# Another place for the even chunks' split operands in a graph layer with a soft mixture of 128 experts

## The chip, the core and the metric

The kernel runs on one core of a Trainium2 chip. The core has a matrix engine (PE, TensorE), a vector engine (DVE), a scalar engine (ACT), a general engine (POOL, GpSimd) and queues for DMAs; each engine takes its instructions in their order, and they wait for one another through semaphores. The metric is the device time of one execution in microseconds, as the median of several runs.

## What is computed

```python
# x: 1354 x 256, adj: 1354 x 1354 (0 or 1), value_weight: 128 x 256 x 256
x = x + relu(concat(xn @ W_self + b_self, agg @ W_nb + b_nb) @ W_comb + b_comb)
#   xn = layernorm(x), agg = (adj > 0) @ xn / max(deg, 1)
distances = norm(layernorm(x)[:, None, :] - positions)        # to 128 positions
attn = softmax(scales / (distances + 0.1), axis=-1)           # 1354 x 128
out = einsum('btn,btd,nde->bte', attn, x2, value_weight)      # x2 = layernorm(x)
x = x + out @ out_W.T + out_b
```

The einsum is nearly all of the work: for each of the 128 experts n, the 1354 x 256 tokens are multiplied by a 256 x 256 matrix, each row of the product is weighted by its attn value, and all are summed.

## The kernel before

The 1354 tokens make 11 tiles of up to 128 rows. Three tiles (0 to 2, the "plain" ones) are multiplied directly; the other eight make four sets (q = 0 to 3) of two tiles, which a scheme with 7 block products in place of 8 multiplies together. The experts come in 64 chunks of 2. All products of the einsum are in a split form: an operand is cut into a high part, which the matrix engine's float32r type holds exactly, and a low part, the rest, and each product is three matmuls (high by high, high by low, low by high). One chunk on PE is 4 sets of 21 matmuls of 256 columns (lines 1247 to 1249) and 3 plain tiles of 6 matmuls of 512 columns (lines 1228 to 1230), 102 in all. The scheduling is written out by hand: each engine's block is a program of its own, in the order of its lines.

For each chunk the weights go through these steps, which are what the change touches:

- SP loads the raw weights into `v_raw[c % 2]` (line 348), when `v_made` says that the chunk before the last has been split.
- POOL mixes them into `v_mix` with four subtractions (`mix_experts`, lines 398 to 401, for the first chunks; lines 509 to 516 in the loop), which also wait for `v_made` of the chunk before.
- ACT copies the raw and the mixed blocks into the high part (`high_raw`, line 589, and `high_mix`, line 593).
- POOL subtracts the high part from the raw and mixed blocks and writes the low part (`low_raw`, line 406, and `low_mix`, line 414). The second raises `v_made`, for which PE waits before it starts the chunk.

Even chunks use index 0 of `v_hi` and `v_lo`, the tensors `v_hi0` and `v_lo0`; odd chunks use index 1, which lies in `w12` (the folded weights of the first layer, no longer wanted by then) and in `y_lo`. In the trace's names these are `v_hi`, `v_lo`, `w` and `y_lo`. The high part of chunk 2 therefore waits until PE has read chunk 0's for the last time.

Before the loop lies a ramp, which runs while the attention weights are still made: eight set products in the order `RAMP` (set, chunk): (0,0), (1,0), (0,1), (1,1), (2,0), (3,0), (2,1), (3,1), here called ramp sets 0 to 7, with the plain products of chunks 0 and 1 between them. Then comes chunk 2, the first of the loop. For each set product DVE adds the two tiles' blocks, weighted by attn, to the sums with four instructions (line 969 where a sum begins, else 970). PE writes a set's first block when DVE has done the set before the last (`set_added`), and its last block when DVE has done three of the four instructions of the set just before (`set_rear`). A plain product is scaled by ACT (line 720, two instructions each) and then added by POOL (line 418). POOL also adds the output bias to the residual of each tile (`residual`, line 446); the eight early ones run in the ramp, four behind the third set's tokens and four behind the mixing of chunk 2. `low_tokens` (line 435) makes the low part of a set's mixed tokens.

`y_hi` is the moving operand of the neighbour aggregates (line 1278) and `maskT`, the turned adjacency mask, their stationary one. Both are last read by the aggregates of the last tile (`agg` reaches 11).

Of the kernel before, what the change touches and what calls it, by code (L numbers as in the profile page):

```python
# [21 lines left out]
F32 = mybir.dt.float32  # L22
# [3 lines left out]
ALU = mybir.AluOpType  # L26
ACT = mybir.ActivationFunctionType

P = 128
# [34 lines left out]
def gnn_ffn(nc, x, adj, W_self, b_self, W_nb, b_nb, W_comb, b_comb,  # L64
# [22 lines left out]
    with ctx:  # L87
# [72 lines left out]
        v_hi = [v_hi0[:], w12.rearrange("p s k (b n c) -> p (s k b) n c", n=PAIR, c=P)]  # L160
        v_lo = [v_lo0[:], flat(y_lo)[:, 0:16 * P].rearrange("p (b n c) -> p b n c", b=8, n=PAIR)]
# [196 lines left out]
        def _(pool):  # L358
# [44 lines left out]
            def low_raw(b, parts=1):  # L403
                for n in range(parts):
                    e = slice(n * PAIR // parts, (n + 1) * PAIR // parts)
                    nc.gpsimd.tensor_tensor(v_lo[b][:, 0:4, e].rearrange("p j n c -> p n j c"),  # L406
                                            v_raw[:, b, e].rearrange("p n (j c) -> p n j c", j=4),
                                            v_hi[b][:, 0:4, e].bitcast(F32).rearrange("p j n c -> p n j c"),
                                            ALU.subtract)

            def low_mix(b, parts=1):
                for n in range(parts):
                    at, hi = slice(n * 4 // parts, (n + 1) * 4 // parts), slice(4 + n * 4 // parts, 4 + (n + 1) * 4 // parts)
                    last = nc.gpsimd.tensor_tensor(v_lo[b][:, hi], v_mix[:, at], v_hi[b][:, hi].bitcast(F32), ALU.subtract)  # L414
                last.then_inc(v_made, 1)
# [36 lines left out]
            low_raw(0)  # L452
# [3 lines left out]
            low_mix(0)  # L456
            pool.wait_ge(rest_in, 16 * REST_LOADS)
            for s in range(TILES):
                r = rows(s)
                if 1 <= s < LAST:  # L460
                    low_turned(s - 1)
                if s in (6, 8):
                    low_tokens((s - 6) // 2)
                if s in (5, 7, 9):
                    mix_tokens((s - 5) // 2)
                if s == 8:
                    pool.wait_ge(v_in[1], 16)
                    mix_experts(1)
                pool.wait_ge(scale2, s + 1)
                nc.gpsimd.tensor_scalar(z_norm[0:r, s:s + 1], mv[0:r, s, 1:2], rstd[0:r, s:s + 1], rstd[0:r, s:s + 1],  # L470
                                        ALU.mult, ALU.mult).then_inc(z_norm_made, 1)


                if s == 9:
                    pool.wait_ge(agg, TILES)
                    pool.wait_ge(inter, 8)
                    pool.wait_ge(v_hi_raw, 2)
                    low_raw(1)
                if s == LAST:
                    pool.wait_ge(v_hi_mix, 2)  # L480
                    low_mix(1)
# [6 lines left out]
            for t in range(EARLY_RESIDUALS // 2):  # L488
                residual(t)
# [8 lines left out]
            low_raw(0)  # L498
            pool.wait_ge(v_hi_mix, 3)
            low_mix(0)  # L500
            for t in range(2):
                pool.wait_ge(plain_scaled, PLAIN + t + 1)
                add_plain(t).then_inc(plain_added, 1)
            base = steps[0]
            with nc.Fori(1, CHUNKS // 2 - 1, engines=[mybir.EngineType.Pool]) as i:
                for b in range(2):
# [16 lines left out]
                    low_raw(1 - b)  # L523
# [15 lines left out]
            low_raw(1)  # L539
# [41 lines left out]
        def _(act):  # L581
# [6 lines left out]
            def high_raw(b):  # L588
                nc.scalar.activation(v_hi[b][:, 0:4].rearrange("p j n c -> p n j c"),  # L589
                                     v_raw[:, b].rearrange("p n (j c) -> p n j c", j=4), ACT.Copy).then_inc(v_hi_raw, 1)  # L590

            def high_mix(b):
                nc.scalar.activation(v_hi[b][:, 4:8], v_mix[:], ACT.Copy).then_inc(v_hi_mix, 1)  # L593
# [45 lines left out]
            for t in range(2, TILES + 2):  # L639
# [89 lines left out]
            for s in range(TILES):  # L729
# [11 lines left out]
                if s < 9:  # L741
# [9 lines left out]
                    if s == 8:  # L751
                        act.wait_ge(v_in[1], 16)
                        act.wait_ge(proj, TILES)
                        high_raw(1)
# [46 lines left out]
            first_plain(2)  # L801

# [7 lines left out]
            act.wait_ge(v_in[0], 32)  # L810
            act.wait_ge(set_done, RAMP.index((3, 0)) + 1)
            high_raw(0)
            act.wait_ge(v_mixed, 3)
            high_mix(0)
# [5 lines left out]
            with nc.Fori(1, CHUNKS // 2 - 1, engines=[mybir.EngineType.Activation]) as i:  # L820
                for b in range(2):
# [6 lines left out]
                    high_raw(1 - b)  # L828
# [13 lines left out]
            for c in (FINAL - 1, FINAL):  # L842
# [4 lines left out]
                if c < FINAL:  # L847
                    act.wait_ge(v_in[1], 8 * CHUNKS)
                    act.wait_ge(set_done, c * SETS)
                    high_raw(1)  # L850
# [259 lines left out]
        def _(pe):  # L1110
# [145 lines left out]
            def first_set():  # L1256
# [4 lines left out]
                set_products(0, 0, None, range(0, 4))  # L1261
                pe.wait_ge(maskT_made, 2 * TILES)
                set_products(0, 0, None, range(4, 7))
# [44 lines left out]

            def ramp_set(n, t=None, b=0):
# [4 lines left out]
                set_products(q, c, n, range(0, 6))  # L1314
                if t is not None:
                    pe.wait_ge(plain_scaled, b * PLAIN + t)
                    plain_products(t, b)
                set_products(q, c, n, range(6, 7))
# [7 lines left out]
            set_products(1, 0, None, (0, 1, 2, 3, 6))  # L1326
            cross_products(9)
            pe.wait_ge(dist2, LAST - 1)
            set_products(1, 0, None, (4, 5)).then_inc(second_done, 1)
# [6 lines left out]
            plain_products(0, 0)  # L1336
# [4 lines left out]
            plain_products(2, 0)  # L1341
# [77 lines left out]
```

## Time and profile before

| | us |
|---|---|
| runs | 1019.84, 1020.13, 1020.68 |
| median | 1020.13 |
| the profiled execution, its own time | 1018.67 |
| its span, first to last instruction | 1016.9 |
| mean granted clock of TensorE | 0.998 |

Times in the trace are counted from the start of the span. A row of the timeline gives the start, the duration, the engine, the line, the operation with output and inputs by name, and in brackets the engine's idle time before it with what ended it. Durations of matmuls overlap: they are pipelined, and the distance from start to start tells the pace.

### The profile page before, as it was taken

What the parts mean: (1) busy time and instruction counts of PE and PEld (TensorE: products, weight loads), DVE (VectorE), ACT (ScalarE), POOL (GpSimd) and SP (SyncE); (2) the same over time, 40 slices, a digit from 0 to 9 for tenths busy, and PEclk for the clock granted to TensorE, in tenths of its full rate; (3) what the DMA queues carried; (4) which work ended last, traced back from release to release, by engine and by line L of the source; (5) the groups of instructions that cost most, each with busy time, mean ns of one, the idle gap of its engine ahead of it and who ended that gap; (6) DMA issues with size and microseconds to landing.
All of it is one profiled execution on the core that took longest, in us unless ns stands there. A gap on an engine that the chain in (4) does not pass through costs nothing.

```text
span 1016.9 us, 20546 instructions
## 1 busy us (share of the span) xinstructions
PE 1001.0 (98%) x7200; PEld 936.6 (92%) x7200; DVE 906.6 (89%) x1271; ACT 358.1 (35%) x756; POOL 772.5 (76%) x672
## 2 busy tenths in 40 slices
PE   8998999999999999999999999999999999999997
PEld 7897899999999999999999999999999999999996
DVE  5888899999999999999999999999999999999996
ACT  3668433333233332333323333233332333323322
POOL 3447788777787777877778777787777877778764
PEclk9999999999999999999999999999999999999999
DMA  7420011111110111111111111110111111111001
GB/s 248 165 66 22 22 41 41 22 40 41 41 41 23 39 41 41 41 24 38 41 41 41 23 39 41 41 41 26 36 41 41 41 25 37 41 41 41 21 1 56
DMA packets 23573, 45.66 MB, mean 45 GB/s; under 512 B 1830, under 2 KB 5306, under 8 KB 23556
## 3 DMA queue, kind: packets, MB, share of 16 engines
q1 hardware_dynamic: 22980, 44.39, 14.6%
q10 hardware_dynamic: 576, 1.05, 0.4%
q8 instruction: 10, 0.16, 0.1%
q14 instruction: 7, 0.06, 0.0%
HBM read 44.05 MB, written 1.39 MB: 45 GB/s over the span
## 4 chain that ended last, share of the span: by engine, by line
PE 91%; DVE 5%; ACT 2%; DMA 1%; issue 1%; SPq 0%; DVEq 0%; ACTq 0%
PE ps L1248 20%; PE ps L1249 20%; PE ps L1247 20%; PE ps L1229 9%; PE ps L1230 9%; PE ps L1228 9%; DMA b_cols<-in_L_gnn_b_nb_dram 1%; DVE attn L1006 1%; PE ps L1385 1%; PE ps L1186 1%; DVE normed L970 1%; PE ps L1188 1%; PE ps L1187 1%; DVE mask L941 1%; ACT attn L707 0%
## 5 line engine op out<-in xcount | busy, mean ns | idle before, releaser
L970 DVE SCALAR_TENSOR_TENSOR skip<-ps,attn_cur,skip 128x640 f32<-128x640 f32 x496 | 404.3, 878 | 38.1 <-PE ps L1249 38.1
L970 DVE SCALAR_TENSOR_TENSOR normed<-ps,attn_cur,normed 128x640 f32<-128x640 f32 x496 | 399.0, 875 | 37.7 <-PE ps L1249 37.7
L720 ACT ACTIVATE adj_sb<-ps,attn_cur 128x256 f32<-128x256 f32 x374 | 157.3, 472 | 599.1 <-PE ps L1230 589.8
L418 POOL TENSOR_TENSOR early<-early,adj_sb 128x512 f32<-128x512 f32 x189 | 233.6, 1236 | 163.3 <-ACT adj_sb L720 163.3
L1247 PE MATMUL ps<-v_hi,t_hi 128*128 128x256 f32 x896 | 252.5, 282 | 3.0 <-ACT attn L682 2.8
L1248 PE MATMUL ps<-y_lo,t_hi 128*128 128x256 f32 x896 | 253.1, 282 | 0.0
L1247 PE MATMUL ps<-w,t_hi 128*128 128x256 f32 x896 | 250.5, 280 | 1.2 <-DVE normed L970 0.5
L1248 PE MATMUL ps<-v_lo,t_hi 128*128 128x256 f32 x896 | 251.5, 281 | 0.0
L1249 PE MATMUL ps<-v_hi,t_lo 128*128 128x256 f32 x896 | 251.5, 281 | 0.0
L1249 PE MATMUL ps<-w,t_lo 128*128 128x256 f32 x896 | 251.4, 281 | 0.0
L1247 PEld LDWEIGHTS ps<-v_hi,t_hi 128*128 128x128 f32 x896 | 168.7, 188 | 9.5 <-ACT attn L682 3.0
L1247 PEld LDWEIGHTS ps<-w,t_hi 128*128 128x128 f32 x896 | 169.9, 190 | 8.0 <-POOL y_lo L414 0.9
L1248 PEld LDWEIGHTS ps<-v_lo,t_hi 128*128 128x128 f32 x896 | 168.8, 188 | 5.8
L1248 PEld LDWEIGHTS ps<-y_lo,t_hi 128*128 128x128 f32 x896 | 168.7, 188 | 5.7
L1249 PEld LDWEIGHTS ps<-v_hi,t_lo 128*128 128x128 f32 x896 | 168.9, 188 | 0.0
L1249 PEld LDWEIGHTS ps<-w,t_lo 128*128 128x128 f32 x896 | 168.5, 188 | 0.0
L406 POOL TENSOR_TENSOR y_lo<-v_raw,w 128x1024 fp32r<-128x1024 f32 x32 | 78.4, 2451 | 1.6 <-issue 1.6
L414 POOL TENSOR_TENSOR v_lo<-v_mix,v_hi 128x1024 fp32r<-128x1024 f32 x32 | 77.0, 2407 | 3.3 <-ACT v_hi L593 3.3
L406 POOL TENSOR_TENSOR v_lo<-v_raw,v_hi 128x1024 fp32r<-128x1024 f32 x32 | 77.0, 2405 | 3.3 <-ACT v_hi L589 3.3
L414 POOL TENSOR_TENSOR y_lo<-v_mix,w 128x1024 fp32r<-128x1024 f32 x32 | 78.8, 2462 | 0.0
L1230 PE MATMUL ps<-v_hi,t_lo 128*128 128x512 f32 x192 | 76.0, 396 | 0.0
L1229 PE MATMUL ps<-v_lo,t_hi 128*128 128x512 f32 x192 | 76.0, 396 | 0.0
(160 smaller groups left out, 1369.5 us busy)
## 6 DMA issues: line engine op xcount, KB each, us to landing
v_raw<-_L_ffn_value_weight_dram SPq DMA_DIRECT2D x64, 512.0 KB, 3.7
adj_sb<-in_adj_dram SPq DMA_DIRECT2D x10, 677.0 KB, 5.4
x_sb<-in_x_dram SPq DMA_DIRECT2D x2, 512.0 KB, 7.2
out_dram<-b_rep SPq DMA_DIRECT2D x6, 128.0 KB, 1.8
early<-in_L_gnn_W_comb_dram ACTq DMA_DIRECT2D x2, 256.0 KB, 7.3
adj_sb<-in_adj_dram SPq DMA_DIRECT2D x1, 391.4 KB
early<-in_L_gnn_W_self_dram ACTq DMA_DIRECT2D x1, 256.0 KB, 4.3
early<-in_L_gnn_W_nb_dram ACTq DMA_DIRECT2D x1, 256.0 KB, 5.8
```

The source lines that it names most:

```text
L406: nc.gpsimd.tensor_tensor(v_lo[b][:, 0:4, e].rearrange("p j n c -> p n j c"), v_raw[:, b, e].rearrange("p n (j c) -> p n j c", j=4), v_hi[ ...
L414: last = nc.gpsimd.tensor_tensor(v_lo[b][:, hi], v_mix[:, at], v_hi[b][:, hi].bitcast(F32), ALU.subtract)
L418: return nc.gpsimd.tensor_tensor(plain_acc[:, t], plain_acc[:, t], scaled[t], ALU.add)
L720: last = nc.scalar.activation(to[:, e].rearrange("p (j c) -> p j c", j=2), src[:, e], ACT.Copy, scale=cols(e))
L941: nc.vector.tensor_scalar(mask[0:r, i % 2, 0:T], adj_sb[0:r, i % ADJ_RING, :], 0.0, None, ALU.is_gt)\
L970: return nc.vector.scalar_tensor_tensor(a, five_at(q, h, e, r), scalar(r, t, e), a, ALU.mult, ALU.add)
L1228: nc.tensor.matmul(dst, hi, vh, start=(k == 0), stop=False)
L1229: nc.tensor.matmul(dst, hi, vl, start=False, stop=False)
L1230: last = nc.tensor.matmul(dst, lo, vh, start=False, stop=(k == K - 1))
L1247: nc.tensor.matmul(dst, hi, vh, start=True, stop=False)
L1248: nc.tensor.matmul(dst, hi, vl, start=False, stop=False)
L1249: last = nc.tensor.matmul(dst, lo, vh, start=False, stop=True)
```

## The change

Three buffers stand in place of two. Chunk 0 keeps the old pair `v_hi0` and `v_lo0` as index 2 (`CHUNK_0`). Index 0, for the even chunks from the third on (2, 4, ... 62), now lies in `y_hi` (high) and `maskT` (low). Index 1 for odd chunks is as it was. ACT's copies of chunk 2 move ahead of the scalings of chunk 1's first two plain products, and wait for `agg` in place of the end of ramp set 5. On POOL the mixing of chunk 2 moves ahead of the fourth set's `low_tokens`, and all eight early residual additions move behind the subtractions of chunk 2's splits. PE's and DVE's order is the same; only PE's operands have other names.

```diff
-        v_hi = [v_hi0[:], w12.rearrange("p s k (b n c) -> p (s k b) n c", n=PAIR, c=P)]
-        v_lo = [v_lo0[:], flat(y_lo)[:, 0:16 * P].rearrange("p (b n c) -> p b n c", b=8, n=PAIR)]
+        v_hi = [flat(y_hi)[:, 0:16 * P].rearrange("p (b n c) -> p b n c", b=8, n=PAIR), w12.rearrange("p s k (b n c) -> p (s k b) n c", n=PAIR, c=P),
+                v_hi0[:]]
+        v_lo = [maskT.rearrange("p s j c -> p (s j c)")[:, 0:16 * P].rearrange("p (b n c) -> p b n c", b=8, n=PAIR),
+                flat(y_lo)[:, 0:16 * P].rearrange("p (b n c) -> p b n c", b=8, n=PAIR), v_lo0[:]]
+        CHUNK_0 = 2
...
@@ POOL, before the loop @@
             pool.wait_ge(inter, TILES)
-            for t in range(EARLY_RESIDUALS // 2):
-                residual(t)
-            low_tokens(SETS - 1)
             pool.wait_ge(v_in[0], 32)
             mix_experts(2)
-            for t in range(EARLY_RESIDUALS // 2, EARLY_RESIDUALS):
-                residual(t)
+            low_tokens(SETS - 1)
             pool.wait_ge(v_hi_raw, 3)
-            low_raw(0)
+            low_raw(0, 0)
             pool.wait_ge(v_hi_mix, 3)
             low_mix(0)
+            for t in range(EARLY_RESIDUALS):
+                residual(t)
...
@@ ACT, before the loop @@
             first_plain(2)
+            act.wait_ge(v_in[0], 32)
+            act.wait_ge(agg, TILES)
+            high_raw(0, 0)
+            act.wait_ge(v_mixed, 3)
+            high_mix(0)
...
-            act.wait_ge(v_in[0], 32)
-            act.wait_ge(set_done, RAMP.index((3, 0)) + 1)
-            high_raw(0)
-            act.wait_ge(v_mixed, 3)
-            high_mix(0)
...
@@ PE, the ramp: chunk 0 by its new index @@
+            split_at = (CHUNK_0, 1)
...
-                set_products(q, c, n, range(0, 6))
+                set_products(q, split_at[c], n, range(0, 6))
```

On ACT, from the scaling of chunk 0's last plain product (written to `early`) to the weights of the loop's first chunks (`attn_cur`), this stood before:

```order
L720 ACTIVATE early<-ps,attn 128x256 [waits attn_made,plain_done]
L720 ACTIVATE early<-ps,attn 128x256
L720 ACTIVATE adj_sb<-ps,attn 128x256 [waits plain_done]
L720 ACTIVATE adj_sb<-ps,attn 128x256
L720 ACTIVATE adj_sb<-ps,attn 128x256 [waits plain_done]
L720 ACTIVATE adj_sb<-ps,attn 128x256
L589 ACTIVATE v_hi0<-v_raw 128x2x4x128 [waits set_done,v_in0]
L593 ACTIVATE v_hi0<-v_mix 128x1024 [waits v_mixed]
L804 ACTIVATE attn_cur<-attn 128x22 [waits attn_made]
```

And this stands there now, at lines that are some three lower or two higher:

```order
L717 ACTIVATE early<-ps,attn 128x256 [waits attn_made,plain_done]
L717 ACTIVATE early<-ps,attn 128x256
L586 ACTIVATE y_hi<-v_raw 128x2x4x128 [waits agg,v_in0]
L590 ACTIVATE y_hi<-v_mix 128x1024 [waits v_mixed]
L717 ACTIVATE adj_sb<-ps,attn 128x256 [waits plain_done]
L717 ACTIVATE adj_sb<-ps,attn 128x256
L717 ACTIVATE adj_sb<-ps,attn 128x256 [waits plain_done]
L717 ACTIVATE adj_sb<-ps,attn 128x256
L806 ACTIVATE attn_cur<-attn 128x22 [waits attn_made]
```

The two copies moved ahead of the scalings of chunk 1's plain products, and the first waits for the aggregates in place of a set.

On POOL, from the end of the last `mix_tokens` to the additions of chunk 1's plain products (`early<-early,adj_sb`), this stood before:

```order
L446 TENSOR_TENSOR x_sb<-x_sb,b_out_bc 128x256 [waits norm2,inter]
L446 TENSOR_TENSOR x_sb<-x_sb,b_out_bc 128x256 [waits norm2] x3
L435 TENSOR_TENSOR t_lo<-early,t_hi 128x512 [waits s_hi_made]
L398 TENSOR_TENSOR v_mix<-v_raw 128x256 [waits v_made,v_in0]
L399 TENSOR_TENSOR v_mix<-v_raw 128x256
L400 TENSOR_TENSOR v_mix<-v_raw,v_mix 128x256 [waits pool_step]
L401 TENSOR_TENSOR v_mix<-v_mix,v_raw 128x256 [waits pool_step]
L446 TENSOR_TENSOR x_sb<-x_sb,b_out_bc 128x256 [waits norm2] x4
L406 TENSOR_TENSOR v_lo0<-v_raw,v_hi0 128x2x4x128 [waits v_hi_raw]
L414 TENSOR_TENSOR v_lo0<-v_mix,v_hi0 128x1024 [waits v_hi_mix]
L418 TENSOR_TENSOR early<-early,adj_sb 128x512 [waits plain_scaled] x2
```

And this stands there now:

```order
L402 TENSOR_TENSOR v_mix<-v_raw 128x256 [waits v_made,v_in0,inter]
L403 TENSOR_TENSOR v_mix<-v_raw 128x256
L404 TENSOR_TENSOR v_mix<-v_raw,v_mix 128x256 [waits pool_step]
L405 TENSOR_TENSOR v_mix<-v_mix,v_raw 128x256 [waits pool_step]
L434 TENSOR_TENSOR t_lo<-early,t_hi 128x512 [waits s_hi_made]
L408 TENSOR_TENSOR maskT<-v_raw,y_hi 128x2x4x128 [waits v_hi_raw]
L413 TENSOR_TENSOR maskT<-v_mix,y_hi 128x1024 [waits v_hi_mix]
L445 TENSOR_TENSOR x_sb<-x_sb,b_out_bc 128x256 [waits norm2] x8
L417 TENSOR_TENSOR early<-early,adj_sb 128x512 [waits plain_scaled] x2
```

The residual additions moved from two places ahead of the splits to one behind them, and the mixing moved ahead of the fourth set's low tokens.

## Rows read from the trace of the kernel before

**Rows 1.** The page: busy time, share of the span and instructions of each engine.

```profile
PE 1001.0 (98%) x7200; PEld 936.6 (92%) x7200; DVE 906.6 (89%) x1271; ACT 358.1 (35%) x756; POOL 772.5 (76%) x672
```

**Rows 2.** Stretches: its bounds and length, busy time of each engine, clock, DMA.

```profile
140.00:980.00 840.00, 840.00 (x6070) 791.57 (x6069) 767.09 (x953) 269.81 (x537) 673.27 (x536) 1.00 0.13 36
```

**Rows 3.** Timeline of PE, end of the ramp: start, duration, line, operation, [idle before].

```profile
121.40 0.28 PE L1249 MATMUL ps<-w,t_lo 128*128 128x256 f32 x1
122.19 0.38 PE L1247 MATMUL ps<-w,t_hi 128*128 128x256 f32 x1 [0.51 <-DVE normed L970]
...
122.54 0.28 PE L1249 MATMUL ps<-w,t_lo 128*128 128x256 f32 x1
122.99 0.39 PE L1247 MATMUL ps<-v_hi,t_hi 128*128 128x256 f32 x1 [0.17 <-DVE normed L970]
...
125.11 0.28 PE L1249 MATMUL ps<-v_hi,t_lo 128*128 128x256 f32 x1
125.44 0.39 PE L1247 MATMUL ps<-v_hi,t_hi 128*128 128x256 f32 x1
...
125.90 0.39 PE L1228 MATMUL ps<-v_hi,t_hi 128*128 128x512 f32 x1
```

**Rows 4.** Timeline of DVE, end of the ramp.

```profile
115.80 1.68 DVE L969 TENSOR_SCALAR normed<-ps,attn 74x640 f32<-74x640 f32 x2 [0.61 <-PE ps L1249]
117.39 1.67 DVE L970 SCALAR_TENSOR_TENSOR normed<-ps,attn,normed 74x640 f32<-74x640 f32 x2
119.67 6.51 DVE L970 SCALAR_TENSOR_TENSOR normed<-ps,attn,normed 128x640 f32<-128x640 f32 x8 [0.61 <-PE ps L1249]
```

**Rows 5.** Timeline of POOL in the ramp.

```profile
102.93 2.83 POOL L446 TENSOR_TENSOR x_sb<-x_sb,b_out_bc 128x256 f32<-128x256 f32 x4 [1.62 <-DVE peak L1007]
106.80 1.30 POOL L435 TENSOR_TENSOR t_lo<-early,t_hi 128x512 fp32r<-128x512 f32 x1 [1.04 <-ACT t_hi L675]
108.05 0.76 POOL L398 TENSOR_TENSOR v_mix<-v_raw 128x256 f32<-128x256 f32 x1
...
111.09 2.83 POOL L446 TENSOR_TENSOR x_sb<-x_sb,b_out_bc 128x256 f32<-128x256 f32 x4
117.24 2.41 POOL L406 TENSOR_TENSOR v_lo<-v_raw,v_hi 128x1024 fp32r<-128x1024 f32 x1 [3.31 <-ACT v_hi L589]
119.61 2.40 POOL L414 TENSOR_TENSOR v_lo<-v_mix,v_hi 128x1024 fp32r<-128x1024 f32 x1
121.97 2.32 POOL L418 TENSOR_TENSOR early<-early,adj_sb 128x512 f32<-128x512 f32 x2
```

**Rows 6.** Timeline of ACT in the ramp.

```profile
111.51 0.84 ACT L720 ACTIVATE adj_sb<-ps,attn 128x256 f32<-128x256 f32 x2 [2.70 <-PE ps L1230]
...
116.11 1.06 ACT L589 ACTIVATE v_hi<-v_raw 128x1024 fp32r<-128x1024 f32 x1
117.06 1.05 ACT L593 ACTIVATE v_hi<-v_mix 128x1024 fp32r<-128x1024 f32 x1
...
123.27 0.84 ACT L720 ACTIVATE adj_sb<-ps,attn_cur 128x256 f32<-128x256 f32 x2 [4.94 <-POOL early L418]
```

**Rows 7.** Timeline of PE: the first product of three chunks that follow one another.

```profile
617.47 0.29 PE L1247 MATMUL ps<-w,t_hi 128*128 128x256 f32 x1
...
631.56 0.28 PE L1247 MATMUL ps<-v_hi,t_hi 128*128 128x256 f32 x1
...
645.70 0.29 PE L1247 MATMUL ps<-w,t_hi 128*128 128x256 f32 x1
```

**Rows 8.** Timeline of PE: two products of the aggregates with `y_hi` as moving operand.

```profile
84.61 0.28 PE L1278 MATMUL ps<-y_hi,maskT 128*74 128x258 f32 x1
...
84.85 0.28 PE L1278 MATMUL ps<-y_hi,maskT 128*74 128x258 f32 x1
```

**Rows 9.** One line of DVE with min/median/max in ns, and POOL's timeline beside its last.

```profile
L1005 DVE TENSOR_SCALAR attn<-attn x9: 190/221/641, 54.8 to 98.5; 128x128 f32<-128x128 f32 x9
...
97.78 1.28 POOL L435 TENSOR_TENSOR t_lo<-early,t_hi 128x512 fp32r<-128x512 f32 x1
```

More of the change, by code:

```diff
@@ L401, in mix_experts, with low_raw, low_mix @@
                 nc.gpsimd.tensor_tensor(v_mix[:, 3], v_mix[:, 1], raw_block(b, B21), ALU.subtract).then_inc(v_mixed, 1)
[L403 to L415, printed above, removed]
+            def low_raw(b, to):
+                nc.gpsimd.tensor_tensor(v_lo[to][:, 0:4].rearrange("p j n c -> p n j c"),
+                                        v_raw[:, b].rearrange("p n (j c) -> p n j c", j=4),
+                                        v_hi[to][:, 0:4].bitcast(F32).rearrange("p j n c -> p n j c"), ALU.subtract)
+            def low_mix(to):
+                nc.gpsimd.tensor_tensor(v_lo[to][:, 4:8], v_mix[:], v_hi[to][:, 4:8].bitcast(F32), ALU.subtract)\
+                  .then_inc(v_made, 1)
             def add_plain(t):
@@ L451, in _ @@
             pool.wait_ge(v_hi_raw, 1)
-            low_raw(0)
+            low_raw(0, CHUNK_0)
             pool.wait_ge(pos_hi_made, 1)
@@ L538, in _ @@
             pool.wait_ge(v_hi_raw, c + 2)
-            low_raw(1)
+            low_raw(1, 1)
             pool.wait_ge(v_hi_mix, c + 2)
@@ L585, in deviations, with high_raw, high_mix @@
                 nc.scalar.activation(std[:, groups[g]], mv[:, groups[g], 1], ACT.Sqrt, bias=eps[:]).then_inc(std1, 1)
-            def high_raw(b):
-                nc.scalar.activation(v_hi[b][:, 0:4].rearrange("p j n c -> p n j c"),
+            def high_raw(b, to):
+                nc.scalar.activation(v_hi[to][:, 0:4].rearrange("p j n c -> p n j c"),
                                      v_raw[:, b].rearrange("p n (j c) -> p n j c", j=4), ACT.Copy).then_inc(v_hi_raw, 1)
-            def high_mix(b):
-                nc.scalar.activation(v_hi[b][:, 4:8], v_mix[:], ACT.Copy).then_inc(v_hi_mix, 1)
+            def high_mix(to):
+                nc.scalar.activation(v_hi[to][:, 4:8], v_mix[:], ACT.Copy).then_inc(v_hi_mix, 1)
             act.dma_start(w_self, W_self.rearrange("(p k) o -> p k o", k=K)).then_inc(w_self_in, 16)
@@ L655, in _ @@
                     act.wait_ge(v_in[0], 16)
-                    high_raw(0)
+                    high_raw(0, CHUNK_0)
                 if t == 11:
                     act.wait_ge(v_mixed, 1)
-                    high_mix(0)
+                    high_mix(CHUNK_0)
             def turned_tokens(t):
@@ L1260, in first_set @@
                 pe.wait_ge(weights_act, 7)
-                set_products(0, 0, None, range(0, 4))
+                set_products(0, CHUNK_0, None, range(0, 4))
                 pe.wait_ge(maskT_made, 2 * TILES)
-                set_products(0, 0, None, range(4, 7))
+                set_products(0, CHUNK_0, None, range(4, 7))
             pe.wait_ge(shares_made, 1)
@@ L1313, in ramp_set @@
                 pe.wait_ge(xT2_lo, tiles_of(q)[1] + 1)
-                set_products(q, c, n, range(0, 6))
+                set_products(q, split_at[c], n, range(0, 6))
                 if t is not None:
                     pe.wait_ge(plain_scaled, b * PLAIN + t)
-                    plain_products(t, b)
-                set_products(q, c, n, range(6, 7))
+                    plain_products(t, split_at[b])
+                set_products(q, split_at[c], n, range(6, 7))
             pe.wait_ge(v_made, 1)
```

23 lines of the change are left out of this document (10 added, 13 removed).

## The prediction

> **What bounds the kernel now.** I read the page's line of engine totals first: PE is busy for 1001.0 us of a span of 1016.9 us, DVE for 906.6, POOL for 772.5, ACT for 358.1 [rows 1]. Then the busy time by stretches: from 140 to 980 us PE is busy for all of the 840.00 us at a granted clock of 1.00, while DVE is busy for 767.09 and POOL for 673.27 [rows 2]. In the loop over the chunks PE alone sets the time, so a split that is ready earlier there buys nothing. What can be won is PE idle time outside the loop, and the change touches the code only from about 103 us (the first POOL residual of before) to the loop's start.
>
> The third view is PE's timeline at the end of the ramp [rows 3]. PE's products of 256 columns start 0.12 us apart. Three starts are later than that: 121.40 to 122.19, 122.54 to 122.99 and 125.11 to 125.44. Less one pitch each this is 0.79 + 0.45 + 0.33 - 3 x 0.12 = 1.21 us, all the idle time of PE that the change could reach. The first belongs to the last product block of set 7 of the ramp, the second to the first product of chunk 2 (the third chunk), the third to the last block of chunk 2's first set. The second is the one to look at, because only there does PE also wait for chunk 2's splits.
>
> The fourth view is DVE's timeline [rows 4]. From 119.67 us on DVE adds without a pause, eight instructions in 6.51 us, 0.81 each: four of ramp set 6, four of ramp set 7. The third ends at about 119.67 + 3 x 0.81 = 122.1, the fourth at 122.9, the seventh at 125.4. PE resumes at 122.19, 122.99 and 125.44. All three gaps thus end with a DVE addition, as the trace names for the first two. DVE itself starts this series when PE ends ramp set 6 (its 0.61 us of idle time before 119.67 ends with PE). The splits of chunk 2 are done earlier: POOL's second subtraction starts at 119.61 and takes 2.40, so it ends at 122.01 [rows 5], 0.98 us before PE's product at 122.99. The splits are close, but they aren't last.
>
> **The change part by part.** It adds and removes no instruction on any engine. It renames operands and moves six kinds of work.
>
> *ACT's two copies of chunk 2.* Before, they wait until PE has ended ramp set 5, the last reader of the old buffer, and start at 116.11 and 117.06, ending at 118.11 [rows 6]. Now they stand behind chunk 0's last scaled plain product and wait for the aggregates, long done. ACT was idle for 2.70 us from the end of that product to its next scaling at 111.51, which PE released [rows 6], so it ended at 108.81. They cost 2.00 us by the rows at 116.11 and 117.06 (0.95 from start to start, then 1.05), so 108.81 to 110.81. Queued behind them is that scaling at 111.51, for which PE's next plain product waits; 2.00 fit into 2.70 with 0.70 to spare. Cost on the path: nothing. If the cover were gone the excess over 0.70 would go to that scaling, not at once to PE.
>
> *POOL's mixing of chunk 2 in front of the fourth set's low tokens.* Before, four residual additions run there, 102.93 to 105.76, and POOL then waits 1.04 us for ACT until 106.80 [rows 5]. Now the four mixing subtractions run there: 108.05 to the next start at 111.09 is 3.04, so 102.93 to 105.97. The low tokens still start at 106.80, with 0.83 to spare, and end at 108.10. Cost: nothing.
>
> *POOL's two subtractions of the splits.* The first can start when ACT's first copy ends, 108.81 + 1.06 = 109.87. Then 2.37 (from 117.24 to 119.61) and 2.40: done at 114.64 instead of 122.01, 7.4 us earlier. PE's need at 122.99 is not moved, so the margin grows from 0.98 to 8.3 us and the gain is nothing: DVE's addition at 122.9 stays last. The load of chunk 4 into the raw buffer, one DMA on SP's queue, leaves 7.4 us earlier; no work of the ramp reads that buffer after the splits.
>
> *Eight residual additions behind the splits.* At 2.83 for four [rows 5] they take 5.66 and end at 120.30. Behind them in POOL's queue stand the two additions of chunk 1's plain products, 2.32 together: 120.30 to 122.62, where before they ran from 121.97 to 124.29. The first ends at about 121.5 instead of 123.1, and ACT's scaling that waited 4.94 us for it (start 123.27) can start 1.6 us sooner. Who waits for that scaling is PE's plain product at 125.90 [rows 3]; it had 125.90 - 124.11 = 1.8 us of margin and gets 3.4. Cost: nothing, and no gain. The same holds for the additions the loop starts with, since PE has no idle time from 125.90 on.
>
> *New places of the operands in 31 even chunks (2 to 62).* No run here shows the split in these two tensors, so I bound it. Two chunks that follow one another at 617.47, 631.56 and 645.70 last 14.09 us (the odd chunk, from the folded weights' and the second tensor's place) and 14.14 us (the even one, from the old place) [rows 7]. This holds in the 13 chunks that I read between 561 and 744 us. If the 0.05 us were the place's doing, the new one could give it back or double it: 31 x 0.05 = 1.55 us either way. That the first new tensor is read at full rate as a moving operand is shown by the aggregates: its products of 258 columns start at 84.61 and 84.85 with one other between, 0.12 each [rows 8]. That is the nearest row, so I take nothing, and keep both ends.
>
> *POOL busy beside DVE where it was idle.* POOL was idle from 113.92 to 117.24; now it works there. A small VectorE instruction on SBUF alone, x9, takes 221 ns in the median and 641 at most, and the long one, at 98.5 us, lies beside a POOL subtraction of 97.78 to 99.06 [rows 9]: DVE was held for 0.42 us. The Trainium skill (SBUF — State Buffer, Who interferes with whom) has a rule for this: VectorE and GpSimd share one pair of ports, which whoever starts first holds for its whole instruction, and nothing else on the engines' side contends. The row at 98.5 us agrees with it. By that page, 0.42 us could be lost for each addition that wants this pair (the third rival). For the additions of the ramp the rows show nothing lost: two additions beside an idle POOL's start at 115.80 take 1.68, two at 117.39 beside a busy one 1.67 [rows 4].
>
> Sum: 0 on the path. The profiled execution took 1018.67 us for its span of 1016.9; the median of the three runs is 1020.13, 1.46 above it. I forecast the profiled time unchanged, and a median of 1020.13 + 0 = 1020.1.
>
> **The rivals.** *The splits were last after all.* If the release at 122.99 was in truth POOL's, and the DVE additions were late for a reason that the earlier splits also remove, all three gaps go: 1.21 us, 1018.9. Against it: each resume is within 0.1 us of a DVE end, and the first gap's wait doesn't involve the splits. Chance 0.07.
>
> *The new place is read faster or slower.* 1018.6 or 1021.7 by the bound. The slower one is the case on the other side: each of an even chunk's 102 products starts later. It decides at 2.04 us, that is 0.066 us for each of 31 chunks or 0.65 ns for a product; the known places differ by 0.05 us. Chance 0.06 on either side, about half beyond 0.2%.
>
> *DVE is held by POOL in the ramp.* If the two pairs at 115.80 and 117.39 were held by 0.42 for each instruction, that is 4 x 0.42 = 1.68, less DVE's 0.61 of idle time before 119.67: +1.07, 1021.2. The equal 1.68 and 1.67 speak against it. Chance 0.05.
>
> *The splits don't come earlier,* because ACT's copy waits for the mixing or POOL is late. Then the trace is as before: 1020.1. Chance 0.04, with the forecast in time.
>
> **How the numbers follow.** Forecast 0.72, with the fourth rival 0.76 at 1020.1; faster cases 0.13 at 1018.6 to 1018.9, slower ones 0.11 at 1021.2 to 1021.7. All of these named times lie within 0.2% (2.04 us) of 1020.13, about what a measurement of this kernel can tell from no change; beyond it lie only about half of each side of the place, the first rival together with a better place, and the third together with a worse one. So faster 0.05, same 0.90, slower 0.05. The range takes in both bounds of the place: 1018.6 to 1021.7.
>
> **What would show it.** In the changed profile the second subtraction of chunk 2 ends near 114.6, eight residuals end near 120.3, ACT's scaling still starts at 111.5, and PE's three gaps near 122 and 125 stand as before, released by DVE. Even chunks still last 14.14 us. The prediction is wrong if PE's gaps shrink (the splits or POOL had a part in them), or if even chunks last longer or shorter than odd ones by more than now.

## The result and the profile after

Over 20 runs of each, the changed kernel takes 1021.02 us in the median (1018.55 to 1023.22), the kernel before 1019.94 us (1018.08 to 1021.02). The ratio is 1.0015, with a 95% interval of 1.0009 to 1.0022: slower by 0.15%, or by 1.08 us if the two medians are taken. The two profiled executions don't show it: 1018.55 us (span 1016.8) after, 1018.67 (1016.9) before. A trace beside a trace therefore can't explain the result; it took several traces of each kernel.

The page of the changed kernel, engine totals, answers to [rows 1]:

```profile
PE 1001.6 (99%) x7200; PEld 938.1 (92%) x7200; DVE 905.7 (89%) x1271; ACT 357.9 (35%) x756; POOL 770.9 (76%) x672
```

The stretch of the loop (bounds, length, busy time of PE, PEld, DVE, ACT and POOL, clock, DMA share and rate) answers to [rows 2]:

```profile
140.00:980.00 840.00, 840.00 (x6069) 792.21 (x6067) 766.57 (x953) 269.28 (x537) 671.77 (x535) 1.00 0.12 36
```

PE is still busy for all of the 840 us, and no other engine is much above 770. Now the ramp. The two starts on PE that end a gap, and DVE's additions, answer to [rows 3, 4]:

```profile
121.92 0.38 PE L1244 MATMUL ps<-w,t_hi 128*128 128x256 f32 x1 [0.51 <-DVE normed L967]
...
122.71 0.39 PE L1244 MATMUL ps<-y_hi,t_hi 128*128 128x256 f32 x1 [0.17 <-DVE normed L967]
```

```profile
115.52 1.68 DVE L966 TENSOR_SCALAR normed<-ps,attn 74x640 f32<-74x640 f32 x2 [0.61 <-PE ps L1246]
117.11 1.67 DVE L967 SCALAR_TENSOR_TENSOR normed<-ps,attn,normed 74x640 f32<-74x640 f32 x2
119.39 6.51 DVE L967 SCALAR_TENSOR_TENSOR normed<-ps,attn,normed 128x640 f32<-128x640 f32 x8 [0.61 <-PE ps L1246]
```

POOL's timeline answers to [rows 5], ACT's to [rows 6]:

```profile
102.33 0.74 POOL L402 TENSOR_TENSOR v_mix<-v_raw 128x256 f32<-128x256 f32 x1 [1.62 <-DVE peak L1004]
...
106.53 1.31 POOL L434 TENSOR_TENSOR t_lo<-early,t_hi 128x512 fp32r<-128x512 f32 x1 [1.13 <-ACT t_hi L672]
109.56 2.40 POOL L408 TENSOR_TENSOR maskT<-v_raw,y_hi 128x1024 fp32r<-128x1024 f32 x1 [1.71 <-ACT y_hi L586]
111.91 2.40 POOL L413 TENSOR_TENSOR maskT<-v_mix,y_hi 128x1024 fp32r<-128x1024 f32 x1
114.26 5.60 POOL L445 TENSOR_TENSOR x_sb<-x_sb,b_out_bc 128x256 f32<-128x256 f32 x8
119.81 2.35 POOL L417 TENSOR_TENSOR early<-early,adj_sb 128x512 f32<-128x512 f32 x2
```

```profile
108.42 1.06 ACT L586 ACTIVATE y_hi<-v_raw 128x1024 fp32r<-128x1024 f32 x1
109.37 1.06 ACT L590 ACTIVATE y_hi<-v_mix 128x1024 fp32r<-128x1024 f32 x1
111.23 0.84 ACT L717 ACTIVATE adj_sb<-ps,attn 128x256 f32<-128x256 f32 x2 [0.81 <-PE ps L1227]
...
121.14 0.84 ACT L717 ACTIVATE adj_sb<-ps,attn_cur 128x256 f32<-128x256 f32 x2 [4.98 <-POOL early L417]
```

The whole ramp of this execution lies 0.28 us earlier than that of before. Taking this off, the moved steps stand within 0.3 us of where the prediction put them, but for POOL's mixing, which starts 0.6 us earlier than its forecast and waits for the low tokens' input all the same. The splits end at 111.91 + 2.40 = 114.31, the residuals at 119.86, the ACT scaling that could have been held starts at 111.23. The two gaps on PE are as long as they were and are ended by DVE; the third, from 124.83 to 125.16 in this trace, is 0.33 us as before.

What remains is the loop's pace. The trace names the first product of each odd chunk; those of chunk 3 and of chunk 63 lie 30 pairs of chunks apart. PE's timeline of the changed kernel, and of the kernel before:

```profile
137.29 0.28 PE L1244 MATMUL ps<-w,t_hi 128*128 128x256 f32 x1
...
984.35 0.28 PE L1244 MATMUL ps<-w,t_hi 128*128 128x256 f32 x1
```

```profile
137.51 0.29 PE L1247 MATMUL ps<-w,t_hi 128*128 128x256 f32 x1
...
984.47 0.29 PE L1247 MATMUL ps<-w,t_hi 128*128 128x256 f32 x1
```

That is 847.06 / 30 = 28.235 us for a pair after and 846.96 / 30 = 28.232 before, no difference to speak of in these two. The even chunks alone last 14.137 us after and 14.139 before, the odd ones 14.099 and 14.093. In the lines of PE from 140 to 980 us something does differ. These are the three products of a set in the even chunks (busy time, mean ns of one, idle time before), before and after:

```profile
L1247 PE MATMUL ps<-v_hi,t_hi 128*128 128x256 f32 x832 | 233.9, 281 | 0.0
...
L1248 PE MATMUL ps<-v_lo,t_hi 128*128 128x256 f32 x832 | 233.4, 280 | 0.0
L1249 PE MATMUL ps<-v_hi,t_lo 128*128 128x256 f32 x831 | 233.0, 280 | 0.0
```

```profile
L1246 PE MATMUL ps<-y_hi,t_lo 128*128 128x256 f32 x832 | 234.3, 282 | 0.0
L1245 PE MATMUL ps<-maskT,t_hi 128*128 128x256 f32 x832 | 234.3, 282 | 0.0
...
L1244 PE MATMUL ps<-y_hi,t_hi 128*128 128x256 f32 x832 | 233.8, 281 | 0.0
```

The second and the third product last 2 ns more from the new tensors. Durations overlap, so this is a mark of the place and not yet a price.

### The profile page after: what moved, and what is told of

It is laid out like the page before. It is cut to its first block, busy times and chain, and to the rows that moved or that the text cites. A ratio compares the mean times of both kernels' runs of the same rounds, so it can differ in the third digit from the quotient of the medians.

```text
span 1016.8 us, 20545 instructions
## 1 busy us (share of the span) xinstructions
PE 1001.6 (99%) x7200; PEld 938.1 (92%) x7200; DVE 905.7 (89%) x1271; ACT 357.9 (35%) x756; POOL 770.9 (76%) x672
## 4 chain that ended last, share of the span: by engine, by line
PE 93%; DVE 4%; ACT 1%; issue 0%; DMA 0%; POOL 0%; DVEq 0%; ACTq 0%
PE ps L1245 21%; PE ps L1246 21%; PE ps L1244 20%; PE ps L1226 9%; PE ps L1225 9%; PE ps L1227 9%; PE ps L1384 1%; DVE attn L1003 1%; DVE normed L967 1%; PE ps L1183 1%; PE ps L1185 1%; DVE mask L938 1%; PE ps L1184 1%; PE ps L1275 0%; PE ps L1277 0%
## 5 line engine op out<-in xcount | busy, mean ns | idle before, releaser
L1245 PE MATMUL ps<-maskT,t_hi 128*128 128x256 f32 x868 | 244.5, 282 | 0.0
L1246 PE MATMUL ps<-y_hi,t_lo 128*128 128x256 f32 x868 | 244.5, 282 | 0.0
L1244 PE MATMUL ps<-y_hi,t_hi 128*128 128x256 f32 x868 | 244.1, 281 | 0.2 <-DVE normed L967 0.2
L1244 PEld LDWEIGHTS ps<-y_hi,t_hi 128*128 128x128 f32 x868 | 164.1, 189 | 6.3 <-DVE normed L967 0.6
L1245 PEld LDWEIGHTS ps<-maskT,t_hi 128*128 128x128 f32 x868 | 163.7, 189 | 5.3
L1246 PEld LDWEIGHTS ps<-y_hi,t_lo 128*128 128x128 f32 x868 | 164.0, 189 | 0.0
L408 POOL TENSOR_TENSOR maskT<-v_raw,y_hi 128x1024 fp32r<-128x1024 f32 x31 | 75.0, 2418 | 1.7 <-ACT y_hi L586 1.7
L1226 PE MATMUL ps<-y_lo,t_hi 128*128 128x512 f32 x192 | 76.0, 396 | 0.0
L1225 PE MATMUL ps<-w,t_hi 128*128 128x512 f32 x192 | 75.8, 395 | 0.0
L1227 PE MATMUL ps<-w,t_lo 128*128 128x512 f32 x192 | 75.6, 394 | 0.0
```

The costliest lines, as they stand in the source:

```text
L408: nc.gpsimd.tensor_tensor(v_lo[to][:, 0:4].rearrange("p j n c -> p n j c"), v_raw[:, b].rearrange("p n (j c) -> p n j c", j=4), v_hi[to][: ...
L1225: nc.tensor.matmul(dst, hi, vh, start=(k == 0), stop=False)
L1226: nc.tensor.matmul(dst, hi, vl, start=False, stop=False)
L1227: last = nc.tensor.matmul(dst, lo, vh, start=False, stop=(k == K - 1))
L1244: nc.tensor.matmul(dst, hi, vh, start=True, stop=False)
L1245: nc.tensor.matmul(dst, hi, vl, start=False, stop=False)
```

## The experiments

The theory after the result was: the order costs nothing, the even chunks' products from `y_hi` and `maskT` do. The rivals: the moved work costs, through POOL or through the raw buffer's earlier load; or the 0.15% is scatter between executions, of the stretch at the lower clock or of the loop.

### One chip: the change, the kernel before against itself, each half of the change

The changed kernel once more, and the kernel before as a control against itself.

> The changed kernel once more, to see the loss of 0.15% again and to have a second trace of it. Theory place (the even chunks' operands are read more slowly from the new tensors): ratio 1.001 to 1.002, and the even chunks in the trace last 14.19 us, not 14.14 (1.5 us over 31 chunks). Theory order (the moved work on ACT and POOL costs PE time in the ramp): ratio 1.001 to 1.002, the same chunks as before, and 1.5 us more between 103 and 126 us. Theory clock (the loss is time at a granted clock of 0.50 around 90 to 98 us, which differs from execution to execution and owes nothing to the change): ratio between 0.999 and 1.002, and a lower mean granted clock wherever the span is longer.

> The kernel before, unchanged, timed against itself: how far two sets of runs of one program lie apart. Theories place and order: ratio 1.000, within 0.0005. Theory clock: up to 0.0015 off 1.000 in either direction, with the mean granted clock differing between its runs.

Measured: the change 1021.12 us, ratio 1.0016 (1.0006 to 1.0025); the control 1019.5 us, 0.9998 (0.999 to 1.0007). On this chip the effect is there, and the kernel before compared with itself comes out at one. One sign didn't come: by theory place the even chunks of e1_again were to last 14.19 us; they last 14.136, as little as in the first trace of the change.

New tensors with the old order:

```diff
 # from the changed kernel: ACT's copies of chunk 2 back behind chunk 1's scalings
+            act.wait_ge(set_done, RAMP.index((3, 0)) + 1)
+            high_raw(0, 0)
 # POOL: residuals 0-3, low tokens, mixing, residuals 4-7, then the splits
```

> The new tensors for the even chunks from the third on, with ACT's and POOL's instructions in the order of before. Theory place: ratio 1.001 to 1.002, as the whole change. Theory order: 1.000. Theory clock: like the kernel before against itself.

Measured: 1021.18 us, 1.0017 (1.0009 to 1.0026). All of the effect is there without any moved work.

The change with POOL's block in its old order (four residuals, low tokens, mixing, four residuals, splits):

> The changed kernel with the eight residual additions at their old places on POOL, four ahead of the fourth set's low tokens and four ahead of chunk 2's splits. By the rows of before the splits are then done at about 118.7 us, still 4 us ahead of PE's need at 122.99. Theory place: ratio 1.001 to 1.002. Theory order: 1.000 if the residuals do it, 1.001 to 1.002 if ACT's early copies do it. Theory clock: like the kernel before against itself.

Measured: 1021.91 us, 1.0022 (1.0013 to 1.003). Putting POOL's work back gives nothing back. On this chip the two strike out the order: what is left of the change is where the operands lie.

### Which of the two tensors

Old order, only the high part or only the low part in its new tensor:

```diff
-        v_lo = [maskT.rearrange(...)[:, 0:16 * P]..., ...]
+        v_lo = [v_lo0[:], ...]                  # e5_high_only
-        v_hi = [flat(y_hi)[:, 0:16 * P]..., ...]
+        v_hi = [v_hi0[:], ...]                  # e6_low_only
```

> Order of before; even chunks from the third on keep their high part in the new tensor y_hi and their low part in the old one. The new places alone were 1.0017 slower with even chunks of 14.16 us. Theory high (the high part, read by two of three products, is what its new place slows): ratio 1.001 to 1.002, 18 products of an even chunk in 2.13 us. Theory low: 1.000, 18 products in 2.11 to 2.12. Theory both: about 1.001, two thirds of the loss.

> Order of before; even chunks from the third on keep their low part in the new tensor maskT and their high part in the old one. Theory high: ratio 1.000, 18 products of an even chunk in 2.11 to 2.12 us. Theory low: 1.001 to 1.002 and 2.13. Theory both: about 1.0005, a third of the loss.

Measured on one chip: high part alone 1021.68 us, 1.0015 (1.0004 to 1.0025); low part alone 1020.45 us, 1.0006 (0.9997 to 1.0014). By the ratios the high part looks like the main one, but the intervals overlap. The lines of PE, 140 to 980 us, high part alone and low part alone:

```profile
L1247 PE MATMUL ps<-v_lo,t_hi 128*128 128x256 f32 x828 | 233.2, 282 | 0.0
L1248 PE MATMUL ps<-y_hi,t_lo 128*128 128x256 f32 x827 | 233.1, 282 | 0.0
```

```profile
L1247 PE MATMUL ps<-maskT,t_hi 128*128 128x256 f32 x829 | 233.8, 282 | 0.0
...
L1248 PE MATMUL ps<-v_hi,t_lo 128*128 128x256 f32 x828 | 231.8, 280 | 0.0
```

The third product goes with the high part's tensor: 282 in `y_hi`, 280 in the old one, whatever the low part does. The second is at 280 only where both are in their old places.

Is the price seen from start to start as well? The expectations look at the first 18 products of a set, its six blocks ahead of the last one. For the fourth set of an even chunk, here are its first product, the first of its last block and the first behind it, in the kernel before and in the change:

```profile
614.27 0.28 PE L1247 MATMUL ps<-v_hi,t_hi 128*128 128x256 f32 x1
...
616.39 0.30 PE L1247 MATMUL ps<-v_hi,t_hi 128*128 128x256 f32 x1
...
616.76 0.39 PE L1228 MATMUL ps<-v_hi,t_hi 128*128 128x512 f32 x1
```

```profile
614.09 0.28 PE L1244 MATMUL ps<-y_hi,t_hi 128*128 128x256 f32 x1
...
616.22 0.28 PE L1244 MATMUL ps<-y_hi,t_hi 128*128 128x256 f32 x1
...
616.58 0.40 PE L1225 MATMUL ps<-y_hi,t_hi 128*128 128x512 f32 x1
```

The 18 products take 2.12 us before and 2.13 after, and the last block takes 0.37 and 0.36: in this set the change loses nothing. In the mean over the loop the 18 take 2.116 us in all four traces of the kernel before, 2.128 to 2.132 in the four of the change, 2.128 with the high part alone and 2.139 with the low part alone. So either part in its new tensor slows them, and that low part alone is free isn't shown. The other three sets don't tell the kernels apart so cleanly: the first takes 2.113 to 2.137 before and 2.129 to 2.138 after.

A start 32 bytes further, to see whether the offset of the high part's start matters, with one more run of the kernel before on that chip:

```diff
-        v_hi = [flat(y_hi)[:, 0:16 * P]
+        v_hi = [flat(y_hi)[:, 8:8 + 16 * P]
```

> The whole change, with the even chunks' high part 32 bytes further into the same tensor, so that its start has the same remainder by 64 bytes as the old tensor's (y_hi begins at a multiple of 64, the old one 32 after one). Theory remainder (the start within 64 bytes sets the pace of the reads): ratio 1.000, 18 products of an even chunk in 2.11 to 2.12 us. Theory place (it is which part of the memory is read, not the remainder): 1.001 to 1.002, 2.13.

> The kernel before once more, for a third trace of it. Theory place: an even and an odd chunk together last 28.20 to 28.23 us as in its two traces so far, less than the 28.24 to 28.27 of the four traces with the new places. Theory clock: the sums of the two kernels overlap.

Measured: shifted 1021.04 us, 1.0011 (1.0002 to 1.0019), its pair 28.265 us; the kernel before 1020.54 us, pair 28.239. The small shift gives nothing back; the 18 products take 2.137.

### Address or tensor: the two exchanged in the memory map

In both kernels `v_hi0` takes the start of `y_hi`, and `y_hi` that of `v_hi0`, with fillers so that the tensors between them stay; those behind lie 4096 bytes further on.

```diff
-        y_hi = sb("y_hi", [P, TILES, D + 2], F32R)
+        v_hi0 = sb("v_hi0", [P, 8, PAIR, P], F32R)
+        sb("gap0", [P, 792])
...
-        v_hi0 = sb("v_hi0", [P, 8, PAIR, P], F32R)
+        y_hi = sb("y_hi", [P, TILES, D + 2], F32R)
+        sb("gap1", [P, 232])
```

> The kernel before with two tensors exchanged in the memory map: v_hi0, the even chunks' high part, now starts where y_hi started, and y_hi where v_hi0 started; all between them stays where it was, all behind moves by 4096 bytes. Code and order are those of before. Theory address (the stretch of memory where y_hi lay is read more slowly while this kernel runs): ratio 1.001 to 1.002, 18 products of an even chunk in 2.13 us. Theory tensor (something else than the address of the high part): 1.000, 2.11 to 2.12 us.

> The whole change on the exchanged memory map: the even chunks' high part from the third chunk on is still in y_hi, which now starts where v_hi0 started; the low part is in maskT as in the change. Theory address: ratio 1.000 to 1.0006 (what the low part alone cost), 18 products of an even chunk in 2.11 to 2.125 us. Theory tensor: 1.001 to 1.002, 2.13 us.

Measured on one chip: the kernel before on the new map 1020.69 us, 1.0002 (0.9993 to 1.0011); the change on it 1020.0 us, 1.0002 (0.9993 to 1.0011). The lines of PE, 140 to 980 us, first before, then the change, both on the exchanged map:

```profile
L1251 PE MATMUL ps<-v_hi,t_lo 128*128 128x256 f32 x824 | 233.4, 283 | 0.0
L1250 PE MATMUL ps<-v_lo,t_hi 128*128 128x256 f32 x824 | 232.4, 282 | 0.0
```

```profile
L1247 PE MATMUL ps<-maskT,t_hi 128*128 128x256 f32 x828 | 233.8, 282 | 0.0
...
L1248 PE MATMUL ps<-y_hi,t_lo 128*128 128x256 f32 x828 | 231.7, 280 | 0.0
```

The mark has changed sides: 283 for the kernel before, 280 for the change. It goes with the address, not with the tensor's name or its earlier use. The times didn't change sides with it, and the change on the old map wasn't timed on this chip. The 18 products of the fourth set are slow in all traces on this map, 2.125 to 2.131 us in the kernel before and 2.134 to 2.139 in the change, which still has its low part in `maskT`. So four kernels were taken to one further chip:

> The changed kernel a third time, beside its version on the exchanged map, on one chip. Theory address: ratio about 1.0015, and the product of a low token part with the high weight part (the third of three) in the even chunks starts the next one after 119 ns. Theory chance (the ratios of the two maps differ by chance): the two kernels of this call with the whole change lie within 0.0004 of each other.

> The whole change on the exchanged map again. Theory address: ratio 1.000 to 1.0006, at least 0.0008 below the changed kernel of this call; the third product's step 116 to 118 ns, the second's (which reads the low part) 120. Theory chance: within 0.0004 of it.

> Order of before, high part of the even chunks in y_hi at its old address, low part in the old tensor, again. Theory address: ratio about 1.0015, third product's step 118 to 121 ns. Theory chance: anything from 1.0000 to 1.0015.

> The kernel before on the exchanged map again (high part at y_hi's former address). Theory address alone: ratio about 1.0015, as with the high part in y_hi there. If it is 1.0005 or less once more while the high part in y_hi there costs 1.001 or more, the address of the high part alone doesn't tell the time, and the distance to other operands or what else lies at the address has a part.

Measured: the change 1021.61 us, 1.0003 (0.9994 to 1.0011); the change on the exchanged map 1022.25, 1.0002 (0.9993 to 1.0011); high part alone 1020.97, 0.9997 (0.9987 to 1.0007); the kernel before on the exchanged map 1020.84, 0.9988 (0.9979 to 0.9998). Here nothing is slower than the kernel before, the change included. What differs here is the kernel before: its 35 runs have a mean of 1021.16 us, where its other sets of runs lie at 1019.4 to 1020.4 (and one, below, at 1021.2), while the change's 1021.41 is what it has everywhere, 1021.2 to 1021.4. Why the kernel before is slower on this chip isn't known; it has no trace there. The third product of the last kernel is at 283 ns again, and it has the lowest ratio. So the mark alone doesn't set the time, and this group doesn't settle between address and tensor.

### Is it scatter? The control a second time

> The kernel before against itself on the chip of this call, and a fourth trace of it. Theory place: ratio 1.000, an even and an odd chunk together 28.20 to 28.24 us. Theory chip (on some chips the kernel before itself runs at the pace of the changed one): 28.24 to 28.29.

> The changed kernel beside it. Theory place: ratio 1.001 to 1.002 and a pair of chunks at least 0.03 us longer than in the trace of the kernel before of this call. Theory chip: the ratio is between 0.9995 and 1.0015 and goes with the difference of the two pairs times 31.

Measured on one chip: the kernel before against itself 1021.37 us, 1.0012 (1.0003 to 1.0021); the change 1021.98 us, 1.0008 (0.9999 to 1.0017). The interval of a program compared with itself leaves out one, so the interval of one comparison tells too little here. The traces say where an execution's time differs. Stretches of 85 to 107 us (columns as above; the clock is the last but two), the kernel before in two executions, then the change in two:

```profile
85.00:107.00 22.00, 17.34 (x106) 14.73 (x104) 19.82 (x49) 19.74 (x63) 15.52 (x21) 0.92 0.09 25
```

```profile
85.00:107.00 22.00, 17.84 (x99) 15.76 (x98) 18.96 (x46) 18.23 (x59) 15.26 (x20) 0.77 0.10 25
```

```profile
85.00:107.00 22.00, 17.44 (x102) 14.95 (x101) 19.61 (x50) 19.48 (x62) 15.34 (x20) 0.84 0.09 25
```

```profile
85.00:107.00 22.00, 17.84 (x100) 15.76 (x99) 18.90 (x46) 18.27 (x59) 15.41 (x20) 0.77 0.10 25
```

Chunk 2 starts at 122.99, 125.17, 122.71 and 125.26 us in these four: it is late by 2.2 to 2.6 us where the mean clock was 0.77, in either kernel. Over all traces of the kernel before it starts at 122.99, 123.35, 124.56 and 125.17, of the change at 122.71, 122.80, 122.28 and 125.26. This clock isn't the cause of the 0.15%, though. Runs with a mean clock of 0.995 or less over the whole execution are 37% of those of the kernel before and 36% of those of the change, with means of 1021.38 and 1022.41 us; the other runs have 1019.79 and 1020.73. The difference is about 1 us in both groups. In the loop there is a second scatter. PE's timeline of e16_before and of e17_after, the same products as above:

```profile
139.76 0.28 PE L1247 MATMUL ps<-w,t_hi 128*128 128x256 f32 x1
...
986.64 0.29 PE L1247 MATMUL ps<-w,t_hi 128*128 128x256 f32 x1
```

```profile
139.84 0.28 PE L1244 MATMUL ps<-w,t_hi 128*128 128x256 f32 x1
...
987.82 0.28 PE L1244 MATMUL ps<-w,t_hi 128*128 128x256 f32 x1
```

846.88 / 30 = 28.229 and 847.98 / 30 = 28.266 us. The traces together:

| | us for a pair of chunks |
|---|---|
| kernel before, four executions | 28.200, 28.229, 28.232, 28.239 |
| change, four executions | 28.234, 28.235, 28.265, 28.266 |
| both new tensors, e3_places, e4_residuals_back | 28.266, 28.262 |
| before on the exchanged map, two executions | 28.288, 28.235 |
| change on the exchanged map, two executions | 28.247, 28.282 |
| high part alone, two executions | 28.250, 28.233 |
| low part alone, e6_low_only | 28.235 |
| high part 32 bytes further, e7_shifted | 28.265 |

The means of the first two lines are 28.225 and 28.250, that of the second and third together 28.255. The difference of 0.025 to 0.030, times 31 pairs, is 0.8 to 0.9 us. It doesn't fall on the even chunks alone: in the mean of the four traces these go from 14.129 to 14.146 us, and the odd ones, whose tensors didn't move, from 14.096 to 14.104. So a third of it stands in chunks whose operands lie where they lay; how it comes about there isn't shown. All runs of this study pooled give the same size: 184 of the kernel before with a mean of 1020.32 us, 55 of the change with 1021.34, 1.0 us or 0.10% apart. The set medians of before reach from 1019.5 to 1021.37 us and those of the change from 1021.02 to 1021.98, so the two still touch.

### Is it the traffic of POOL or ACT into the new place?

The change, with POOL's low-part subtractions, or ACT's high-part copies, in the loop cut to 8 columns:

```diff
-                    low_raw(1 - b, 1 - b)
+                    low_raw_small(1 - b, 1 - b)     # 8 columns; low_mix alike
-                    high_raw(1 - b, 1 - b)
+                    high_raw_small(1 - b, 1 - b)    # 8 columns; high_mix alike (the other kernel)
```

> The changed kernel with POOL's two subtractions for the low parts cut to 8 columns in the loop (61 of 64 chunks are then computed from stale low parts). If POOL's traffic on the memory is what slows PE's products (theory traffic of POOL), 18 products of an even chunk take 2.11 us, as the best of the kernel before, and a pair of chunks 28.20 or less. If not: 2.13 and 28.24 to 28.27.

> The changed kernel with ACT's two copies for the high parts cut to 8 columns in the loop (60 chunks are then computed from stale high parts). Theory traffic of ACT: 18 products of an even chunk take 2.11 us and a pair of chunks 28.20 or less. If not: 2.13 and 28.24 to 28.27.

Measured: 1020.66 us (POOL cut) and 1021.85 us (ACT cut), one run each. The stretch of the loop, POOL cut and ACT cut:

```profile
140.00:980.00 840.00, 840.00 (x6061) 791.13 (x6060) 766.37 (x952) 269.58 (x536) 414.99 (x535) 1.00 0.12 36
```

```profile
140.00:980.00 840.00, 840.00 (x6066) 791.33 (x6065) 766.29 (x952) 170.49 (x538) 670.48 (x534) 1.00 0.13 36
```

POOL falls from 671.77 to 414.99 us, ACT from 269.28 to 170.49, and the pair stays at 28.266 us in both (138.47 to 986.46 and 139.65 to 987.62, over 30). That is the slower of the change's two paces, and the 18 products stay at 2.128, so neither ACT's writes of the high part nor POOL's reads of it and writes of the low part make it. POOL's mixing and additions, the 414.99 us that are left, were not cut. By the Trainium skill (SBUF — State Buffer, Who interferes with whom) only VectorE and GpSimd contend on the engines' side; these two runs agree with it for PE.

No kernel of the study beats the kernel before by more than a comparison of it with itself shows.

## Why the prediction was right and where it failed

**ACT's two copies of chunk 2: right.** Forecast 108.81 to 110.81, seen 108.42 to 110.43. The scaling behind them still waits for PE (0.81 us), so they cost nothing.

**POOL's mixing ahead of the fourth set's low tokens: right.** POOL still waits 1.13 us for ACT before the low tokens.

**The splits: right.** Done at 114.31 against the 114.64 forecast. PE resumes at 122.71 by DVE's addition as before. The first rival (the splits were last after all, 1018.9 us) falls: the splits come 8.4 us before the need and the two gaps are as long as they were.

**Eight residual additions behind the splits: right.** They end at 119.86 (120.30 forecast) and ACT's scaling behind the next additions comes at 121.14 in place of 123.27. e4_residuals_back shows no gain from putting them back.

**POOL busy beside DVE: right.** The pairs of additions take 1.68 and 1.67 us, the same as in [rows 4], though POOL now works beside both. The third rival (+1.07 us) falls.

**The splits don't come earlier:** this rival fell too; they came 7.7 us earlier.

**New places of the operands in 31 even chunks: this step failed.** I took 0, with bounds of 1.55 us either way, and gave the slower end 0.06. The slower end is what came, at a part of its price: 0.8 to 1.0 us by the traces and the pooled runs, and 1.08 by the medians of the first 20 runs. The row that I took as the nearest, `y_hi` read by the aggregates at 0.12 us for a product [rows 8], is written to 0.01 us. The effect is 0.025 to 0.03 us for a pair of chunks, 0.12 to 0.15 ns for each of its 204 products, which such a row can't show. The other row, 14.14 against 14.09 for an even and an odd chunk [rows 7], did show that chunks in two places differ by more than this, so a zero taken from the coarser row had little behind it, and 0.06 for the slower end was too little. That the place makes this 0.05 isn't shown either: in e2_control, the same program, the two last 14.106 and 14.094.

**The sign that was named was blind to this.** The prediction was to be wrong if even chunks last longer or shorter than odd ones by more than now. They differ by 0.038 us in the first profile of the change and by 0.047 before, and in no trace of the change by more than 0.047: the odd chunks grew as well.

**PE alone sets the loop: nearly.** PE's busy time can't show a short wait, since its products overlap. In all four traces of the kernel before the first product of the last block in an even chunk's fourth set is followed by the next after 0.138 us in place of some 0.118, and it starts 0.138 us after the end of the DVE addition for which it waits. In the change it comes 0.154 us or more after that and is followed after 0.117 to 0.119. PE probably waits for DVE there by some 0.02 us, which the slower products of the change hide.

The forecast of 1020.1 us was 0.9 us short of 1021.02; the sum was right but for this term. That 1021.02 lies inside the stated range, and near the 1021.2 of the third rival, is luck: that rival's hold of DVE didn't happen. Part of the 0.15% may also be scatter: a comparison of the kernel with itself gave 0.12% once and -0.02% once, and on one chip the change came to 1.0003.

**What stays open.** That it is the places and not the order follows from e3_places and e4_residuals_back beside the control, on one chip only; elsewhere the kernel before itself has come out as slow, in 2 of 8 sets of runs (1021.2 in the mean). Why one place is slower isn't known. The start within 64 bytes was not it (e7_shifted), nor ACT's or POOL's traffic into the new places. The mark on the third product follows the address, but the times on the exchanged map didn't follow the mark, so it isn't shown that the mark is the cause. Nor is it known why one program runs at 28.235 in one execution and at 28.266 in another.

## What to carry to other kernels

Where one engine is busy for all of a loop, its operands' place is a term of the sum: here 0.12 ns for each of 6324 products (31 pairs of chunks) is 0.8 us, so bound a renamed operand by the spread between the places already in use, not by a row that rounds to 10 ns. Where another engine's work ends the wait, as DVE's additions did here, work that is done 7.7 us earlier gives nothing. For effects of 0.1%, compare the kernel before with itself on the same chip first, and read the pace from several executions.

## What the runs showed of the hardware

**The length of a stretch at the lower clock differs between executions of one program.** PE idles for 1.0 and 2.8 us between 88 and 94 us while it waits for ACT. In or just behind these gaps its granted clock falls to 0.50 (1.2 GHz), and it runs at that for a while before it is back at 1.00 (2.4 GHz). In the profiled execution of the kernel before the stretch ends at about 97.6 us, in e17_after at about 102.7 us. The mean clock from 85 to 107 us came out at 0.92, 0.84 or 0.77, and the loop's start moved by up to 3 us (122.28 to 125.26).

**The place of an operand changes a matmul's record by two or three nanoseconds.** The same product with the high part at one address lasts 280 ns in the mean of some 830, at the other 282 to 283, in every trace. From start to start, in the mean over the loop worked out from the timelines, that third product comes 117.0 to 118.1 ns before the next at the first address and 118.8 to 120.8 at the second. In the even chunk a part of this is probably hidden: in the kernel before, the three products of the fourth set's last block take 0.375 to 0.377 us, in the change 0.354 to 0.358.
